# The maximum of the softmax as two stacked rows, and a new order of the attention halves

## The diff under test

Minus the maximum, in two bf16 parts, becomes two more rows of the stacked operand, with rows of ones on the other side, so the transposed scores come out with the maximum taken off and the selector matmuls go. A DMA that ScalarE issues brings the two rows from `nm_T`, which ScalarE now copies in place of VectorE. In each half all four `S_` come ahead of the `T_`, the values stand between them, the turning of the maximum stands before the last `T_`, and the routed rows are turned behind the values. VectorE takes the top of the routing later, and the normalisation between reductions 2 and 3.

```diff
-        nm_T = [sb(f"nm_T{j}", [P, P], BF16) for j in range(2)]
+        nm_T = [sb(f"nm_T{j}", [NMAX * HEADS, P], BF16) for j in range(2)]
...
-        stack = [[sb(f"stack{p}{s_}", [KROWS, 2, HEADS, S], BF16) for s_ in range(2)] for p in range(2)]
+        stack = [[sb(f"stack{p}{s_}", [KROWS + NMAX, 2, HEADS, S], BF16) for s_ in range(2)] for p in range(2)]
...
+            def ones_beside(p):
+
+                sp.dma_start(stack[p][1][KROWS:KROWS + NMAX, :, :, :].rearrange("r j h s -> r (j h) s"),
+                             ones_rows[0:NMAX, None, 0:S].to_broadcast([NMAX, 2 * HEADS, S])).then_inc(max_ld[p], 16)
...
                 if g == 0:
-                    pe.wait_ge(nmT_r, m + 1)
+                    pe.wait_ge(max_ld[j], 16 * n + 32)
...
                 for q in range(HG):
                     h = HG * g + q
-                    o = b[:, q * P:(q + 1) * P]
-                    pe.matmul(o, stack[p][1][:, j, h, :], stack[p][0][:, j, h, :], start=False, stop=False)
-                    last = pe.matmul(o, sel_max[:, h, :], nm_T[j][:, :], start=False, stop=(q == HG - 1))
+                    last = pe.matmul(b[:, q * P:(q + 1) * P], stack[p][1][:, j, h, :], stack[p][0][:, j, h, :],
+                                     start=False, stop=(q == HG - 1))
...
                 S_(0)
-                if j == 0 and has(-2):
-                    turn_x2(n - 2, p)
-                T_(0)
+                if j == 1 and has(1) and has(-1):
+                    front_v(n + 1, 1 - p)
                 S_(1)
                 if j == 1 and has(-2):
                     counts(n - 2, p)
+                if bef:
+                    values(bn, (1 - p) if j == 0 else p, bj)
+                if j == 0 and has(-2):
+                    turn_x2(n - 2, p)
+                S_(2)
+                S_(3)
                 if j == 0 and has(-2):
                     logits(n - 2, p)
+                T_(0)
                 T_(1)
-                if j == 1 and has(1) and has(-1):
-                    front_v(n + 1, 1 - p)
-                S_(2)
                 if bef:
-                    values(bn, (1 - p) if j == 0 else p, bj)
-                S_(3)
+                    out_proj(bn, bj)
                 if fronts:
                     front_tr(*pair_at(n, p, turn, 2))
                 T_(2)
+                if nxt:
+                    turn_max(np_, nj)
                 T_(3)
                 if fronts:
                     front_qk(n + 2, p)
-                if bef:
-                    out_proj(bn, bj)
-                if nxt:
-                    turn_max(np_, nj)
...
+            def copy_nmT(n, j):
+
+                m = n * 2 + j
+                act.wait_ge(nmT_ps, m + 1)
+                if not isinstance(n, int) or n >= 1:
+                    act.wait_ge(max_ld[j], 16 * n + 16)
+                nc.scalar.activation(nm_T[j][:, :], bank[6][0:NMAX * HEADS, 2 * P:2 * P + P // 2].bitcast(BF16), ACT.Copy).then_inc(nmT_r, 1)
+
+            def send_max(n, p, j):
+
+                act.wait_ge(nmT_r, n * 2 + j + 1)
+                act.dma_start(stack[p][0][KROWS:KROWS + NMAX, j, :, :], nm_T[j][:, :]).then_inc(max_ld[j], 16)
...
+                if j == 1 and has(1) and has(-1):
+                    copy_v(n + 1, 1 - p)
+                if bef:
+                    invert(bn, bj)
                 if j == 0 and has(-2):
...
                 if cur:
                     exps(n, j, 0)
                     exps(n, j, 1)
-                if j == 1 and has(1) and has(-1):
-                    copy_v(n + 1, 1 - p)
-                if bef:
-                    invert(bn, bj)
                 if j == 0 and has(2) and has(0):
                     copy_aT(n + 2, p)
                 if cur:
                     exps(n, j, 2)
+                if nxt:
+                    copy_nmT(nbuf[0], 0 if j else 1)
+                if cur:
                     exps(n, j, 3)
+                if nxt:
+                    send_max(nbuf[0], nbuf[1], 0 if j else 1)
...
-                dve.wait_ge(nm_s, m * 3 + 1)
-                nc.vector.scalar_tensor_tensor(out=nm_rest[j][:, :], in0=mx[j][:, :], scalar=-1.0, in1=nm_part[j][:, 0, :],
+                dve.wait_ge(nm_s, m * 2 + 1)
+                nc.vector.scalar_tensor_tensor(out=nm_part[j][:, 1, :], in0=mx[j][:, :], scalar=-1.0, in1=nm_part[j][:, 0, :],
                                                op0=ALU.mult, op1=ALU.subtract).then_inc(nm_s, 1)
-                dve.wait_ge(nm_s, m * 3 + 2)
-                nc.vector.tensor_copy(nm_part[j][:, 1, :], nm_rest[j][:, :]).then_inc(nm_s, 1)
...
-                if j == 0 and has(-2):
-                    route_top(n - 2, p)
-                if nxt:
-                    reduce_max(np_, nj, 2)
                 if j == 1 and has(-1):
                     ln_norm(n - 1, 1 - p, NPAIR)
                 if nxt:
-                    reduce_max(np_, nj, 3)
+                    reduce_max(np_, nj, 2)
                 if bef:
                     normalise(bn, bj)
                 if nxt:
+                    reduce_max(np_, nj, 3)
+                if j == 0 and has(-2):
+                    route_logits(n - 2, p)
+                if nxt:
                     split_max(np_, nj)
-                    copy_nmT(np_, nj)
                 if bef:
                     residual(bn, bp, bj)
                 if j == 1 and has(-2):
                     route_rows(*pair_at(n, p, turn, -2))
                 if j == 0 and has(-2):
+                    route_top(n - 2, p)
                     route_hot(n - 2, p)
```

More of the change, by code:

```diff
@@ L33 @@
 NEG = -30000.0
-POOLN = 5 * 2 + 2 + 4 + 4 + 4 + 3 + 4 + 2
+POOLN = 5 * 2 + 2 + 4 + 4 + 4 + 4 + 2
 POOL1 = 18
@@ L179, in build @@
         ones_pad = sb("ones_pad", [P, HG * VW])
-        sel_max = sb("sel_max", [P, HEADS, P], BF16)
         mask_q = sb("mask_q", [P, HG, P], BF16)
@@ L189, in build @@
         nm_part = [sb(f"nm_part{j}", [P, P // HEADS, HEADS], BF16) for j in range(2)]
-        nm_rest = [sb(f"nm_rest{j}", [P, HEADS]) for j in range(2)]
-        nm_T = [sb(f"nm_T{j}", [P, P], BF16) for j in range(2)]
+        nm_T = [sb(f"nm_T{j}", [NMAX * HEADS, P], BF16) for j in range(2)]
         pT = [sb(f"pT{j}", [P, HG, HG * P]) for j in range(2)]
@@ L264, in build @@
         s_prep = sem("dve_prep")
-        s_aprep = sem("act_prep")
         s_xtr = sem("x_transposed")
@@ L288, in build @@
         s_ps, red = sem2("s_ps"), sem("red")
-        nm_s, nmT_ps, nmT_r = sem("nm_split"), sem("nmT_ps"), sem("nmT_r")
+        nm_s, nmT_ps, nmT_r, max_ld = sem("nm_split"), sem("nmT_ps"), sem("nmT_r"), sem2("max_rows_loaded")
         t_ps, p_r, pv_ps = sem("t_ps"), sem("p_r"), sem("pv_ps")
@@ L294, in build @@
         early_done = sem("early_phases_done")
-        c3, rw_ld, rw_t = sem("consts3"), sem("rw_loaded"), sem("rw_turned")
+        c3, rw_ld = sem("consts3"), sem("rw_loaded")
         pad_w = sem("pad_rows_written")
@@ L428, in spread @@
                 sp.wait_ge(q_st, 3 * n + 3)
+                if isinstance(n, int) and n < 2:
+                    ones_beside(p)
                 w = scr[p]
@@ L542, in _ @@
             const(ones_pad[:, :].rearrange("p (q c) -> p q c", c=VW)[:, :, 0:HD], [], 1.0)
-            const(sel_max[:, :, :], [(ALU.not_equal, -HEADS * i, [[-1, HEADS], [0, P]], 1, 1.0) for i in range(NMAX)], 0.0)
             const(mask_q[:, :, :], [(ALU.is_gt, 0, [[0, HG], [1, P]], -1, 0.0)], NEG)
@@ L681, in _ @@
             pe.wait_ge(rw_ld, 16)
-            pe.transpose(bank[5][:, 0:NE], rw_nat[:, :], ident[0:NE, 0:NE]).then_inc(rw_t, 1)
+            pe.transpose(bank[5][:, 0:NE], rw_nat[:, :], ident[0:NE, 0:NE]).then_inc(s_wT, 1)
             pe.wait_ge(s_prep, PREP)
@@ L825, in scores @@
                     h = HG * g + q
-                    last = pe.matmul(b[:, q * P:(q + 1) * P], stack[p][0][:, j, h, :], stack[p][1][:, j, h, :],
+                    last = pe.matmul(b[:, q * P:(q + 1) * P], stack[p][0][0:KROWS, j, h, :], stack[p][1][0:KROWS, j, h, :],
                                      start=False, stop=(q == HG - 1))
@@ L831, in turn_max @@
                 m = n * 2 + j
-                pe.wait_ge(nm_s, m * 3 + 3)
+                pe.wait_ge(nm_s, m * 2 + 2)
                 wait(pe, an_r, m - 1)
@@ L840, in scores_T @@
                 if g == 0:
-                    pe.wait_ge(nmT_r, m + 1)
+                    pe.wait_ge(max_ld[j], 16 * n + 32)
+                    if isinstance(n, int) and n == 0 and j == 0:
+                        pe.wait_ge(max_ld[1], 16)
                 wait(pe, p_r, m * 4 + g - 1)
@@ L856, in values @@
                 pe.wait_ge(v_r, n + 1)
+                pe.wait_ge(nmT_r, m + 2 if not isinstance(m, int) else min(m + 2, NB))
                 wait(pe, an_r, m)
@@ L1022, in _ @@
             act.wait_ge(s_w, 16 * 7)
-            nc.scalar.activation(a_neg[:, :], a_log[:, :], ACT.Exp).then_inc(s_aprep, 1)
+            nc.scalar.activation(a_neg[:, :], a_log[:, :], ACT.Exp)
             def hi(n, p):
```

(12 more changed lines are left out.)

## The program it belongs to

```python
xq, xk, xv = (proj(q, wq), proj(k, wk), proj(v, wv))
scores = jnp.einsum('bhqd,bhkd->bhqk', xq, xk) / math.sqrt(HD)
causal = jnp.tril(jnp.ones((seqlen, seqlen), dtype=bool))
scores = jnp.where(causal[None, None], scores, -jnp.inf)
probs = jax.nn.softmax(scores.astype(jnp.float32), axis=-1).astype(xq.dtype)
out = jnp.einsum('bhqk,bhkd->bhqd', probs, xv)
...
router_logits = x @ router_w.T
routing_weights = jax.nn.softmax(router_logits.astype(jnp.float32), axis=-1)
top_k_weights, top_k_index = jax.lax.top_k(routing_weights, TOP_K)
```

## The kernel as it stood

| | before |
|---|---|
| median of 3 runs | 752.55 us (751.57 to 753.2) |
| profiled execution | 752.55 us, span 750.7 us |
| PE busy in the span | 671.5 us (89%) |
| DVE busy | 471.4 us (63%) |
| ACT busy | 371.6 us (50%) |
| attention, 320 to 400 us | PE 77.20, DVE 59.92, ACT 39.85 us busy, granted clock 1.00, DMA share 0.50 |

### One profiled run, no edit

The page is one execution under the profiler, slowest core; times in us unless marked ns, Lnnn a source line. Parts: engine busy times, 40 slices in busy tenths (PEclk is TensorE's granted clock), DMA queues, the critical chain, the costliest instruction groups (busy, mean ns, idle before and its releaser), DMA issues.

```text
span 750.7 us, 22145 instructions
## 1 busy us (share of the span) xinstructions
PE 671.5 (89%) x7069; PEld 577.8 (77%) x7070; DVE 471.4 (63%) x1697; ACT 371.6 (50%) x925; POOL 292.4 (39%) x456
## 2 busy tenths in 40 slices
PE   5999999996999999999999998779999999999920
PEld 5999999995777777777777776558888888888820
DVE  3667788876667776777777774664444454444435
ACT  2455555553344555445444543555555555555507
POOL 8456767663002322223222234403333343334333
PEclk9999999997899999999999998799999999999975
DMA  7799992005855455554445430641111111111145
GB/s 203 137 205 200 203 199 53 0 1 127 196 141 121 126 136 136 126 121 119 119 122 132 117 79 31 183 124 45 43 44 42 42 42 42 49 42 42 32 156 198
DMA packets 116617, 80.30 MB, mean 107 GB/s; under 512 B 42072, under 2 KB 105440, under 8 KB 116576
## 3 DMA queue, kind: packets, MB, share of 16 engines
q1 hardware_dynamic: 111072, 68.68, 40.7%
q0 software_dynamic: 4352, 8.99, 4.1%
q10 hardware_dynamic: 1152, 2.10, 0.7%
HBM read 40.06 MB, written 37.57 MB: 103 GB/s over the span
## 4 chain that ended last, share of the span: by engine, by line
PE 76%; DVE 8%; issue 5%; ACT 5%; DMA 3%; SPq 2%; ACTq 0%; POOL 0%; DVEq 0%; POOLq 0%
PE bank L994 14%; PE bank L1010 9%; PE bank L741 6%; PE bank L1001 5%; PE bank L722 3%; PE bank L849 3%; PE bank L848 3%; PE bank L844 3%; PE bank L823 3%; PE bank L860 3%; PE bank L826 2%; PE bank L864 2%; PE bank L767 2%; PE bank L778 2%; ACT f_o L1230 2%
## 5 line engine op out<-in xcount | busy, mean ns | idle before, releaser
L1148 ACT ACTIVATE pT<-bank 128x512 f32<-128x512 f32 x128 | 76.4, 597 | 70.8 <-PE bank L849 66.7
L1403 DVE TENSOR_REDUCE mx<-bank 128x4 f32<-128x512 f32 x128 | 86.3, 687 | 36.8 <-PE bank L826 23.0
L994 PE MATMUL bank<-w_all,xeh 128*128 x288 | 108.8, 419 | 0.0
L330 POOL TENSOR_TENSOR spare_pool<-minus_half 1x1 f32<-1x1 f32 x88 | 16.1, 183 | 207.8 <-DVE y_out L1575 118.4
L645 POOL DMA_INDIRECT parts<-y_out,part_i x72 | 70.8, 983 | 31.8 <-issue 30.5
L1010 PE MATMUL bank<-w_all,hT 128*128 x576 | 76.3, 275 | 0.9 <-DVE y_out L1575 0.9
L848 PE MATMUL bank<-stack 72*128 72x128 bf16 x512 | 73.6, 221 | 0.0
L849 PE MATMUL bank<-nm_T,sel_max 128*128 128x128 bf16 x512 | 73.5, 220 | 0.0
L1010 PEld LDWEIGHTS bank<-w_all,hT 128*128 128x128 f32 x576 | 70.0, 192 | 1.3 <-issue 1.3
L625 POOL DMA_INDIRECT slots<-row,slot_i x64 | 62.7, 979 | 19.5 <-issue 19.2
L1568 DVE TENSOR_TENSOR hid<-sg,bank 128x512 f32<-128x512 f32 x72 | 49.5, 687 | 29.8 <-ACT sg L1217 26.7
(11 more groups left out here) (256 smaller groups left out, 1795.7 us busy)
## 6 DMA issues: line engine op xcount, KB each, us to landing
stack<-scr SPq DMA_DIRECT2D x192, 96.0 KB
slots<-pad_rows SPq DMA_DIRECT2D x8, 2145.0 KB, 28.6
xs_in<-slots SPq DMA_DIRECT2D x72, 65.0 KB, 1.8
y_in<-parts SPq DMA_DIRECT2D x16, 256.0 KB, 5.7
scr<-qk_part SPq DMA_DIRECT2D x16, 192.0 KB, 2.3
scr<-qk_part SPq DMA_DIRECT2D x32, 96.0 KB, 2.4
x_nat<-in_x_dram SPq DMA_DIRECT2D x8, 256.0 KB, 5.5
a_in<-x_nat SPq DMA_DIRECT2D x16, 128.0 KB
```

The costliest lines, as they stand in the source:

```text
L994: last = pe.matmul(b[:, :], xx[q][:, :], mine[:, w + part, :], start=(z_ == 0), stop=(z_ == 2))
L1148: nc.scalar.activation(pT[j][:, g, :], bank[4 + g % 2][:, :], ACT.Exp, scale=HD ** -0.5).then_inc(p_r, 1)
L1403: nc.vector.tensor_reduce(mx[j][:, HG * g:HG * g + HG], bank[2 + g % 2][:, :].rearrange("p (h k) -> p h k", h=HG), AX_X, ALU.max).then_inc ...
```

## Forecast, written ahead of the run

The prediction took TensorE to set the pace of attention, with VectorE in the chain in a pair's second half. Saving 1.4 us a pair, 22 us less a little at the ends, it took 752.55 - 21.5 = 731.0 us, between 724.0 and 742.0.

## On the chip

The kernel now needs 2.9% less time.

The kernel after takes 730.33 us (median of 4 runs, 726.96 to 733.58) against 752.06 us before (median of 4 runs): 0.9711 of the time, 95% interval 0.968 to 0.9743, so 21.7 us less. The profiled execution took 733.58 us, span 731.8 us. Of all executions in this document one fell into a slower state, 749.28 us with the selectors left out of the old order; it is left out of the comparisons.

A forecast was written before the change was run, and what follows sets the result against it.

The forecast's parts named there:

- TensorE bounds attention, and VectorE paces part of the second half of a pair: Attention stage: TensorE busy 77.20 of 80 us; in a pair's second half the chain runs over VectorE, reductions 3.54 us apart.
- A pair loses 1.86 us of selector work: Transposed groups on TensorE: 16 selector matmuls fewer each half, 0.93 us a half, 1.86 us a pair, 30 us over 16 pairs.
- VectorE takes back 0.5 us of a pair: Second half of a pair: TensorE waits some 0.5 us on VectorE for its maximum, leaving 1.4 us saved a pair.
- 7.3 us had been estimated: VectorE, second half of a pair: from its first reduction through normalisation, two more reductions, attention's scaling and split, about 7.3 us.
- 22 us in all, "less a little at the ends": Whole attention stage: 1.4 us a pair gives 22 us saved, slightly less at the ends; 21.5 us was subtracted.
- The transfer of the two rows has about a microsecond to spare: First half of a pair: work between sending the maximum rows and first use hides the transfer, about a microsecond to spare.
- The way to a slower time is rows that queue behind other copies and land late in every half, 755 us: Every half: maximum rows queue behind restacking copies, costing 1 us beyond the 0.93 us saving, about 755 us; slower given 0.05.

## Afterwards

### Why the prediction was right, and where a step missed

The prediction, 731.0 us in a range of 724 to 742 us, holds the 730.33 us measured, but two of its terms were off in opposite directions, so the closeness is partly luck. Main cause: 16 selector matmuls a half are gone from TensorE, which sets the pace of the attention stage. A transposed group of four heads fell from 0.68 us to 0.44 us, and the step of a pair from 17.54 us to 15.92 us. Leaving the selectors out of the kernel before, with nothing else changed, gave 733.53 us against 750.98 us (a gain of 9 to 19 us by the interval of the ratio). Putting them back into the kernel after, with its new order kept, gave 746.74 us, so the order, with the shorter split and the copy moved to ScalarE, is worth 4.2 us by itself.

- **TensorE bounds attention, and VectorE paces part of the second half of a pair (right).** TensorE was busy for 96.64 of 100 us before and is busy for 92.04 us after, with the granted clock at 1.00 in both.
- **A pair loses 1.86 us of selector work (right).** Four groups in each of two halves, 0.24 us each, are 1.92 us. The Trainium skill, "TensorE: Matmul & The Clock Gate", section "Wait — 56ns, not 53.3ns?", gives 55.6 ns from start to start for 128 columns at 2.4 GHz; the trace agrees, with four matmuls in 0.22 us.
- **VectorE takes back 0.5 us of a pair, waited for where the maximum is turned, so 1.4 us remain (near for the selectors, wrong in place, and the order was put at nothing).** The 11 pairs in the middle saved 1.62 us each. In the new order the selectors account for 1.43 us of it: with them put back a pair took 17.35 us. The other 0.19 us are the new order's own, which the prediction did not count. At the turning TensorE lost only 0.2 us (0.42 us from the group before it, where 0.22 us is usual). VectorE's split ended 6.55 us after its first reduction began, where 7.3 us had been estimated. The longest wait came earlier, 0.84 us at the last score group, behind the reductions of groups 0 and 1, which begin 3.54 us apart before and after. It is no price of the missing selectors, since it was 0.85 us with them put back; it belongs to the new order. With the selectors gone but the old order kept, the step of a pair was 16.34 us, and 0.47 us of waiting for the scaled attention stood in it. The new order, which scales attention ahead of the last reduction, does not have that wait.
- **22 us in all, "less a little at the ends" (wrong term, offset by the one before).** The profiled execution was 18.9 us shorter than before. The 11 middle pairs saved 17.9 us of it, two early steps from one query projection to the next 2.0 us, and 5.2 us were saved behind the last one; attention began 1.1 us later, and one pair at its start lost 5.1 us (22.80 us against 17.72 us). In that pair the stack of the third pair came 3 us later than before (216.07 against 213.09 us) while TensorE was ready 1 us sooner, and then TensorE ran at half its step until about 222 us. Six loads of the first experts' weights stand ahead of that stack in the sync engine's queue. With them moved to the end of attention the pair took 15.16 us and the kernel 723.92 us. They stood there before the change too; after it the queue reached them 2.45 us later, with two transfers of the rows of ones new in it. The new order asks for the stack early even without these: with the selectors put back and no rows of ones TensorE waited 1.91 us for it. A pair's saving set too low and a loss at the start not seen came out at nearly the forecast sum.
- **The transfer of the two rows has about a microsecond to spare (right in the middle of attention, and too small there).** It is issued 4.22 us before it is needed. With the old order kept and only the rows brought by the transfer, its 1.92 us stood in the chain that ended last and the kernel took 866.38 us. So some 2.3 us are to spare in the new order, an estimate from these two figures. At the start of attention it took 4.62 us, and TensorE waited 0.56 us. The new order gains little by itself, but with the old one the transfer costs far more than the selectors did. By the Trainium skill, "DMA: Bandwidth & Descriptors", section "Anatomy of one DMA — SWDGE (gpsimd) path", a transfer that GpSimd issues has about 2.0 us that do not shrink with its size. This transfer, 8 KB and issued by ScalarE, took 1.92 us, near that figure, in the middle of attention, but not at its start.
- **The way to a slower time is rows that queue behind other copies and land late in every half, 755 us (right that late rows are the danger; the queueing is not shown).** With the old order and the rows brought by the transfer they were late in most halves, because little work lay between sending and use: TensorE waited for them 16 times between 200 and 440 us, 1.9 us on average. The kernel took 866.38 us, far more than 755 us, and there TensorE also lost its clock: 0.81 granted on average between 300 and 400 us.

Open: how the delay of the stack at the start of attention divides between the six loads' issuing, what they move, and the rows of ones was read from the traces and not tried apart. The 0.84 us wait a pair was not tried away either.

### What to carry to other kernels

A correction that is added by matmuls of its own can ride in the contraction of the main matmul if that has rows to spare: 72 rows became 74 at no cost, and 512 matmuls went. The rows then come through a transfer (here 1.92 us, and 4.62 us at the start of attention), so order the work first such that its use lies well behind its sending (here 4.22 us). When a stage gets faster, look at its entry: a queue that had just kept up can now be waited for, and what stands ahead in it (here six weight loads that were not yet needed) is worth moving.

### What was not expected of the hardware

A long wait of TensorE cost more than its length. After the 4.73 us wait at the start of attention the matmuls took 0.40 us from a mask to its group instead of 0.22 us, until about 222 us, with the granted clock at 0.50. Short waits did not always do this: with 0.84 us once a pair the granted clock stayed at 1.00 between 300 and 400 us. In the run with the rows late, waits of 0.5 to 2.2 us came two or three times a pair there, the mean granted clock was 0.81, and a pair took 24.20 us against 15.92 us in the kernel after.
